# Attention of a macaron block: operands stacked by DMA, two heads in the two 64-row halves of TensorE

## What was changed

Everything outside attention stays, apart from the PSUM banks of the feed-forward and where the tiles lie in SBUF. All q and k products now come before the v products, and five of the eight v products are spread over the first two steps of the attention loop. Each normalised q and k tile is turned once, by four 128x128 transposes; the norm's weight and bias are applied by ScalarE while it leaves PSUM, and the high and low parts are stored turned (`staged`). The stacks are no longer built by GpSimd and turned by TensorE: for each "quad" (two groups of four heads) sixteen DMAs copy rows of `staged`, and constant rows from DRAM, into `ring`, 1.66 MB in a quad. The two row maxima of a group reach the ring by a small turn on TensorE, a ScalarE copy and two DMAs. Two heads lie in the two 64-row halves of `ring`, and each product of pass A and B reads one half (52 or 54 rows) and writes its own PSUM bank. The causal mask is now added in pass A too, and in both passes by products of 64 rows with the identity (32 a group in each pass, 16 a group before in all). VectorE takes the maxima with one plain reduction over PSUM for a unit of two or four heads, six a group, in place of sixteen. Passes A and B share three slots of two PSUM banks. A first part of the DMAs waits for the last q, k product, since `ring` lies over `qk_hi` and `qk_lo`.

```diff
-CON = 6
-A_UNITS = 12
-B_OPS = 6
+SCORED = 52
+SHIFTED = 54
+CON_ROWS = 10
+QUAD_DMAS = 16 * 16
...
+UNITS_A = ((3, (0,)), (3, (1,)), (2, (0,)), (2, (1,)), (1, (0, 1)), (0, (0, 1)))
+UNITS_B = ((0, (0,)), (0, (1,)), (1, (0,)), (1, (1,)), (2, (0, 1)), (3, (0, 1)))
+NU = 6
+B_OF_KC = ((0, 1), (2, 3), (4,), (5,))
 WARM = 2
...
+def place_units():
+    slot, before, last, taken = {}, {}, {}, 0
...
     for s in STEPS:
...
+        staged = [at(56192, "staged0", [P, 4, KC, S], F32R), at(88960, "staged1", [P, 4, KC, S], F32R)]
+        z = at(121728, "z", [P, ZS, D], F32)
+        vext = at(129920, "vext", [P, B, QT, H, VW], F32)
+        ring = at(147392, "ring", [P, RINGS, 2, KC, S], F32R)
...
+            def load_quad(Q):
+                b, i, p = Q // 4, Q % 4, phys_of(Q)
+                if Q == 0:
+                    sp.wait_ge(con_saved, 16)
+                    sp.wait_ge(qk_done, 2 * TILES)
+                elif Q == 2:
+                    sp.wait_ge(v_done, TILES)
+                elif Q >= RINGS:
+                    sp.wait_ge(b_filled, NU * (2 * (Q - RINGS) + 2))
+                sp.wait_ge(z_staged, TILES * (b + 1))
+                for e in range(2):
+                    heads = slice(2 * HD * i + HD * e, 2 * HD * i + HD * e + HD)
+                    for a, kinds in ((0, (0, 1, 0)), (1, (2, 2, 3))):
+                        for r, kind in enumerate(kinds):
+                            rows = slice(ROWS * e + HD * r, ROWS * e + HD * r + HD)
+                            sp.dma_start(ring[rows, p, a].bitcast(F32),
+                                         staged[b][heads, kind].bitcast(F32)).then_inc(quad_loaded[p], 16)
+                    rows = slice(ROWS * e + 3 * HD, ROWS * e + SCORED)
+                    sp.dma_start(ring[rows, p, 0].rearrange("p k s -> p (k s)").bitcast(F32),
+                                 con_rows[i, e, 0:4].bitcast(F32)).then_inc(quad_loaded[p], 16)
+                    rows = slice(ROWS * e + 3 * HD, ROWS * e + SHIFTED)
+                    sp.dma_start(ring[rows, p, 1].rearrange("p k s -> p (k s)").bitcast(F32),
+                                 con_rows[i, e, 4:CON_ROWS].bitcast(F32)).then_inc(quad_loaded[p], 16)
+            def load_shift(G):
+                p = phys_of(quad_of(G))
+                sp.wait_ge(m_taken, G + 1)
+                for e in range(2):
+                    rows = slice(ROWS * e + SCORED, ROWS * e + SHIFTED)
+                    sp.dma_start(ring[rows, p, 0, 2 * (G % 2):2 * (G % 2) + 2, :].bitcast(F32),
+                                 m_t[HD * e:HD * e + HD, G % 2, :].bitcast(F32)).then_inc(shift_loaded[G % 2], 16)
+            def attention_loads():
+                load_quad(0)
+                load_quad(1)
+                for s in range(1, NG + 1):
+                    load_shift(s - 1)
+                    if s == 1:
+                        load_quad(2)
+                    if s >= 4 and s % 2 == 0 and s // 2 + 1 < QUADS:
+                        load_quad(s // 2 + 1)
+                    if s == 11:
+                        load_piece(piece_no["gu", 1, 1])
+                        load_piece(piece_no["wd", 1, 0])
...
+            def build_halves():
+                link(nc.gpsimd.memset(ident_half[:, :], 0.0))
+                for base in (0, ROWS):
+                    link(nc.gpsimd.affine_select(out=ident_half[:, ROWS:2 * ROWS], in_=ident_half[:, ROWS:2 * ROWS],
+                                                 compare_op=ALU.not_equal, fill=1.0, base=base, pattern=[[1, ROWS]],
+                                                 channel_multiplier=-1))
+                for half, base, sign in ((after_half, 0, 1), (before_half, -ROWS, -1)):
+                    for tile, shift in ((half, base), (upper, base + (-sign * ROWS if sign > 0 else ROWS))):
+                        link(nc.gpsimd.memset(tile[:, :], 0.0))
+                        link(nc.gpsimd.affine_select(out=tile[:, :], in_=tile[:, :], compare_op=ALU.is_ge,
+                                                     fill=MASKED, base=shift, pattern=[[-sign, P]],
+                                                     channel_multiplier=sign))
+                    link(nc.gpsimd.tensor_copy(half[ROWS:P, :], upper[ROWS:P, :]))
+                nc.gpsimd.memset(upper[:, :], 0.0).then_inc(masks_ready, 1)
...
+            def z_low(n):
+                t, j = divmod(n, 2)
+                cols = slice(P * (t % QT), P * (t % QT) + P)
+                pool.wait_ge(z_hi_ready, n + 1)
+                nc.gpsimd.tensor_tensor(staged[t // QT][:, 2 * j + 1, :, cols],
+                                        y[:, 1 + n % 2, :].rearrange("p (k n) -> p k n", k=KC),
+                                        staged[t // QT][:, 2 * j, :, cols].bitcast(F32),
+                                        ALU.subtract).then_inc(z_staged, 1)
...
+            for n in range(2 * TILES):
+                t, j = divmod(n, 2)
+                act.wait_ge(z_turned, n + 1)
+                if n >= 2:
+                    act.wait_ge(z_staged, n - 1)
+                for k in range(KC):
+                    last = nc.scalar.activation(y[:, 1 + n % 2, k * P:(k + 1) * P], ps[:, z_bank(n), k * P:(k + 1) * P],
+                                                ACT.Identity, bias=wb[:, 2 * j + 1, k:k + 1],
+                                                scale=wb[:, 2 * j, k:k + 1])
+                last.then_inc(z_taken, 1)
+                act.wait_ge(z_taken, n + 1)
+                nc.scalar.activation(staged[t // QT][:, 2 * j, :, P * (t % QT):P * (t % QT) + P],
+                                     y[:, 1 + n % 2, :].rearrange("p (k n) -> p k n", k=KC),
+                                     ACT.Copy).then_inc(z_hi_ready, 1)
+            def exp(G, i):
+                kc, js = UNITS_B[i]
+                idx, w = NU * G + i, len(js) * (S - kc * P)
+                bank = 2 * slot_of_unit["B", G, i]
                 act.wait_ge(b_filled, idx + 1)
...
+            def take_shift(G):
+                act.wait_ge(m_turned, G + 1)
+                if G >= 2:
+                    act.wait_ge(shift_loaded[G % 2], 32 * (G // 2))
+                nc.scalar.activation(m_t[0:2 * HD, G % 2, :], ps[0:2 * HD, TB, 0:P], ACT.Copy).then_inc(m_taken, 1)
...
+            def take_max(G, i):
+                qt, js = UNITS_A[i]
+                bank, w = 2 * slot_of_unit["A", G, i], P * (qt + 1)
+                dve.wait_ge(a_filled, NU * G + i + 1)
+                if len(js) == 1:
+                    scores, top = ps[:, bank:bank + 2, 0:w], row_max[:, G % 2, :, js[0], qt]
+                else:
+                    scores = ps[:, bank:bank + 2, 0:2 * w].rearrange("p e (j n) -> p e j n", j=2)
+                    top = row_max[:, G % 2, :, :, qt]
+                nc.vector.tensor_reduce(top, scores, mybir.AxisListType.X, ALU.max).then_inc(max_taken, 1)
             def shift(G):
-                sq = stack_q[:, G % 3]
-                m = row_max[:, G % 2]
-                dve.wait_ge(a_emptied, maxima_taken(G, A_UNITS - 1))
-                dve.wait_ge(t_filled, fill_no["QA", 1, G] + 1)
-                link(nc.vector.tensor_copy(sq[:, :, :, 4], m))
-                nc.vector.tensor_tensor(sq[:, :, :, 5], m, sq[:, :, :, 4].bitcast(F32),
-                                        ALU.subtract).then_inc(shift_ready, 1)
-            def evacuate_k(j, G):
-                dve.wait_ge(t_filled, fill_no["K", j, G] + 1)
-                if G < 4:
-                    dve.wait_ge(k_zeroed, 2 * G + j + 1)
-                nc.vector.tensor_copy(k_t[ROWS:P, G % 4, 2 * j + 1, :],
-                                      ps[ROWS:P, fill_bank("K", j, G), :]).then_inc(t_emptied, 1)
+                m = row_max[:, G % 2].rearrange("p e j t -> p e (j t)")
+                split = mcols[:, G % 2, 0:2 * HD].rearrange("p (e l n) -> p e l n", e=2, l=2)
+                if G == 0:
+                    dve.wait_ge(mcols_zeroed, 1)
+                if G >= 2:
+                    dve.wait_ge(m_turned, G - 1)
+                dve.wait_ge(max_taken, NU * (G + 1))
+                link(nc.vector.tensor_copy(split[:, :, 0, :], m))
...
             def normalise_output(G):
-                g = G % GROUPS
+                b, i = G // GROUPS, quad_of(G) % 4
                 dve.wait_ge(o_turned, G + 1)
-                turned = ps[:, PV, :].rearrange("p (t h d) -> p t h d", t=QT, h=GH)
+                if G == GROUPS:
+                    dve.wait_ge(quad_loaded[phys_of(3)], quad_count(3))
+                turned = ps[:, TB, :].rearrange("p (t h d) -> p t h d", t=QT, h=GH)
                 link(nc.vector.reciprocal(rsum[:, :, :], turned[:, :, :, HD]))
-                dst = attn.rearrange("p t (h d) -> p t h d", d=HD)[:, :, GH * g:GH * g + GH, :]
-                for qt in range(QT):
-                    o = nc.vector.tensor_tensor(dst[:, qt], turned[:, qt, :, 0:HD],
-                                                rsum[:, qt, :].unsqueeze(2).broadcast_to([P, GH, HD]), ALU.mult)
```

(185 more changed lines are left out.)

667 lines of the change are left out of this document (263 added, 404 removed).

## What the kernel has to compute

```python
# x: (2, 512, 512) float32; D = 512, H = 32 heads of 16
x = x + 0.5 * ffn(layernorm(x))       # RMS norm, gate and up (1792 x 512), silu, down
x = x + attention(layernorm(x))
x = x + 0.5 * ffn(layernorm(x))

# attention:
qkv = clip(einsum('bsd,ed->bse', h, w_qkv), -8, 8)
q, k, v = split(qkv, 3, axis=-1)
q = layer_norm(q, q_ln_w, q_ln_b)     # over all 512 columns, then 32 heads of 16
k = layer_norm(k, k_ln_w, k_ln_b)
scores = einsum('bqhd,bkhd->bhqk', q, k) * 16 ** -0.5
scores = where(causal, scores + slope[h] * (key - query), -inf)
probs = softmax(scores)
out = einsum('bsd,ed->bse', einsum('bhqk,bkhd->bqhd', probs, v), w_out)
```

## Baseline

| what | value |
|---|---|
| time, median of 3 runs | 816.84 us (816.77 to 818.61) |
| span of the profiled execution | 815.0 us |
| PE busy, whole span | 789.0 us (97%) |
| DVE, ACT, POOL busy, whole span | 369.3, 246.1, 305.4 us |
| 350 to 400 us (inside attention): PE, DVE, ACT, POOL busy | 48.62, 38.30, 35.48, 19.39 us |
| 400 to 450 us (inside attention): PE, DVE, ACT, POOL busy | 50.00, 36.51, 34.49, 11.51 us |
| granted clock of TensorE in all slices of the page | 0.9 or more of full speed |
| DMA traffic | 33.23 MB, mean 41 GB/s |

### One profiled run, no edit

How to read it: one execution, slowest core, us unless ns; L and a number is a source line. 1 busy time by engine, 2 the same in 40 slices (tenths; PEclk the granted TensorE clock), 3 DMA queues, 4 the chain that set the end, 5 groups by cost and what they waited for, 6 DMA issues and landing times.

```text
span 815.0 us, 11270 instructions
## 1 busy us (share of the span) xinstructions
PE 789.0 (97%) x4236; PEld 605.4 (74%) x4236; DVE 369.3 (45%) x1005; ACT 246.1 (30%) x378; POOL 305.4 (37%) x349
## 2 busy tenths in 40 slices
PE   3999999999999999999999999998999999999998
PEld 2788888888887788566666666665888888888886
DVE  6422111122255888887777757774631211132111
ACT  4421210121101000367667636767422110011200
POOL 5475530165376225653131303004355540055500
PEclk9999999999999999999999999999999999999999
DMA  6122200031122200010000000001022210012011
GB/s 206 39 78 78 91 27 0 1 104 54 63 84 72 91 1 1 0 41 2 1 2 1 1 1 2 1 1 37 4 74 69 78 64 14 1 64 66 14 44 60
DMA packets 12582, 33.23 MB, mean 41 GB/s; under 512 B 1392, under 2 KB 1392, under 8 KB 12528
## 3 DMA queue, kind: packets, MB, share of 16 engines
q1 hardware_dynamic: 12528, 32.51, 12.1%
HBM read 30.41 MB, written 2.10 MB: 40 GB/s over the span
## 4 chain that ended last, share of the span: by engine, by line
PE 90%; DVE 3%; ACT 2%; issue 2%; POOL 2%; DMA 1%; SPq 0%; ACTq 0%; DVEq 0%
PE ps L998 21%; PE ps L996 21%; PE ps L997 21%; PE ps L1116 5%; PE ps L1173 5%; PE ps L1187 5%; PE ps L1210 5%; PE ps L1192 2%; PE ps L1155 1%; DMA x<-x_in 1%; PE ps L1162 1%; PE ps L1156 1%; PE ps L1015 1%; PE ps L1125 1%; POOL k_t L557 1%
## 5 line engine op out<-in xcount | busy, mean ns | idle before, releaser
L998 PE MATMUL ps<-xt_lo,gu_hi 128*128 128x512 f32 x448 | 176.5, 394 | 0.0
L996 PE MATMUL ps<-xt_hi,gu_hi 128*128 128x512 f32 x448 | 176.1, 393 | 0.2 <-issue 0.2
L997 PE MATMUL ps<-xt_hi,gu_lo 128*128 128x512 f32 x448 | 175.5, 392 | 0.0
L818 DVE TENSOR_TENSOR act_f<-ps,silu_g 128x512 f32<-128x512 f32 x56 | 38.7, 691 | 228.1 <-PE ps L998 136.2
L487 POOL TENSOR_TENSOR act_lo<-act_f,act_hi 128x512 fp32r<-128x512 f32 x56 | 72.5, 1294 | 177.0 <-ACT act_hi L609 176.5
L891 DVE CUSTOM_DVE_ANT_0 y<-ps,mask 128x128 f32<-128x128 f32 (+3 forms) x256 | 113.6, 488 | 47.7 <-PE ps L1173 46.3
L599 ACT ACTIVATE silu_g<-ps 128x512 f32<-128x512 f32 x56 | 33.5, 598 | 302.6 <-PE ps L998 302.5
L996 PEld LDWEIGHTS ps<-xt_hi,gu_hi 128*128 128x128 f32 x448 | 84.1, 188 | 19.6 <-issue 1.2
L997 PEld LDWEIGHTS ps<-xt_hi,gu_lo 128*128 128x128 f32 x448 | 84.1, 188 | 19.2
L998 PEld LDWEIGHTS ps<-xt_lo,gu_hi 128*128 128x128 f32 x448 | 84.1, 188 | 18.5
L996 PE MATMUL ps<-wd_hi,act_hi 128*128 128x512 f32 x224 | 87.7, 391 | 0.0
(11 more groups left out here) (105 smaller groups left out, 1104.6 us busy)
## 6 DMA issues: line engine op xcount, KB each, us to landing
raw<-w_gu SPq DMA_DIRECT2D x28, 512.0 KB, 3.2
raw<-w_down SPq DMA_DIRECT2D x28, 256.0 KB, 2.6
raw<-w_qkv SPq DMA_DIRECT2D x6, 512.0 KB, 3.3
x<-x_in SPq DMA_DIRECT2D x8, 256.0 KB, 7.5
out<-x SPq DMA_DIRECT2D x8, 256.0 KB, 2.0
raw<-w_out SPq DMA_DIRECT2D x2, 512.0 KB, 5.1
cq<-con_q SPq DMA_DIRECT2D x1, 384.0 KB, 5.5
ck<-con_k SPq DMA_DIRECT2D x1, 384.0 KB, 6.1
```

What stands on the lines that cost most here:

```text
L818: nc.vector.tensor_tensor(act_fs[f][:, n % 2, :], ps[:, 2 + n % 2, :], silu_gs[f][:, n % 2, :], ALU.mult).then_inc(act_f_ready, 1)
L996: nc.tensor.matmul(dst, w[0], v[0], start=first, stop=False)
L997: nc.tensor.matmul(dst, w[1], v[0], start=False, stop=False)
L998: return nc.tensor.matmul(dst, w[0], v[1], start=False, stop=last)
```

## On the chip

Change in run time: +1.2%.

The changed kernel takes 826.61 us (median of 4 runs, 823.11 to 834.47) against 817.73 us before (4 runs): a ratio of 1.012, interval 1.007 to 1.017. It is slower, by about 1%; 760 us was forecast. The four runs of the changed kernel spread over 11 us, so a difference of 8 or 9 us against them is known to some 5 us. The profiled executions last 821.3 and 815.0 us.

A forecast was written before the change was run, and what follows sets the result against it. TensorE was taken to bound attention, a group falling from 13.0 to 9.2 us: 817 - 61 (16 groups) + 8 (transposes) - 5 (filler products) + 3 (first load) = 762 us, named 760, 8 times in 10 between 732 and 790.

The forecast's parts named there:

- 3 us were put down for them: Attention's operand loads: hidden behind two groups (18 us), except the first, which the v products cover but for some 3 us.
- the rate of the copies: Loads into the ring: a quad moves 1.66 MB; at 512 KB in 3.2 us that is 10 us.
- The milder rival: Copies of 16 partitions at half the weight loads' rate, 20 us a quad, set the pace: about 785 us; no chance given.
- The prediction's sum: Whole kernel: 817 - 61 + 8 - 5 + 3 = 762 us, named as 760.
- the fills: TensorE in attention: 24.3% of a group's 13.0 us, 3.2 us a group, which the change removes.
- The two halves of the array: TensorE in passes A and B: if both halves work at the same time, 5.8 us shrink to about 2.9.
- passes A and B: TensorE's score products in attention: from 5.8 to about 2.9 us a group, if the halves overlap.
- The masks: TensorE in attention: from 16 products at 60 ns to 64; in pairs 1.9 us a group, 0.9 us more.
- an allowance of 1.0: Attention: TensorE needs 8.2 us a group; with three shared PSUM slots coupling three engines, 9.2 us was taken, an estimate.
- A step: One group in attention: 9.2 us, an estimate, 3.8 us less than before.
- the forecast gain: Attention: 3.8 us less a group, times 16, is 61 us.
- the forecast's terms: 61 us gained in attention, 8 given back for 64 transposes, some 5 saved on filler products, 3 for the first load.

## Review

### Why the prediction was wrong

**The main cause: the loads of the operands cost 46 us, and 3 us were put down for them.** The operands of two groups (a quad, 1.7 MB; eight in all, numbered from 0) are brought into their ring by sixteen copies, most of them of 16 partitions. Such a load takes 19.8 us. With four loads of all 128 partitions from DRAM in its place (2.1 MB), tiles and order the same, the kernel falls from 817.8 to 771.9 us. About 25 us of it come from quads 3 to 7 (without their loads the kernel took 801.9 in place of 826.6 us). The remaining 21 us come from the first three: TensorE stands still for 10.0 us before the first pass A and 8.0 us before pass B of the second group, and runs at a low clock around it.

**The step that failed is the rate of the copies, taken from the wrong row.** The prediction put 10 us on a quad because 512 KB of weights landed in 3.2 us. That row is a load of 128 partitions. The copies of 16 partitions moved 94 to 104 GB/s with the DMA engines 85 to 92% busy, the wide loads 376 GB/s. With half the bytes and the same number of DMAs for quads 3 to 7 the kernel took 802.6 us, as without those loads: bytes at this rate, not the count of DMAs, set the pace. The Trainium skill, page "SBUF — State Buffer", section "Door 1: The DMA port swizzle", says that DMA bandwidth depends on how many of 16 ports the partitions reach, and lists 104 GB/s for partitions 0 to 15 and 328 GB/s for all 128, at 1 MiB. By that rule, the traces agree for the copies, though they are of 128 KB each: 104 GB/s from 316 to 326 us, where they run alone. The wide loads moved more than the page lists. Copies that read DRAM and wrote the same rows reached 131 GB/s, above what the page lists for 16 partitions, and the kernel took 813.0 us in place of 826.6. Only the source differed, so the written side is not the whole of it; how the rest divides between the written side, the form of sixteen rows and the number of DMAs stays open.

**The milder rival had the right mechanism and the wrong size.** The prediction allowed that copies at half the rate, 20 us a quad, would set the pace and leave 785 us. A quad did take 20 us. But 785 us counts a load against two full steps (a step is the work of one group on TensorE). A slot of the ring comes free only when pass B of the quad three before it is done, which leaves two steps, 20.7 us, for a load that starts late behind the two copies of the maxima in the same queue. Pass A then waits 4.4, 2.0 and 2.5 us for quads 3, 4 and 5. The maxima's copies in turn stand behind a whole quad, which cost the second group's pass B 8.0 us. And the first quad can't start before the last q, k product, since the ring lies over the weights of q and k; 3 us were allowed for it and 10.0 were lost.

**The clock was left out.** Where TensorE waits for copies its granted clock falls from 2.4 to 1.2 GHz: 0.50 from 320 to 330 us, 0.67 from 360 to 380, 0.70 from 400 to 420. Filler products before four of the five long waits, and before one short one, brought 8.5 us (826.6 to 818.1) with the loads left as they were. Without the loads of quads 3 to 7 the traces differ by 20.9 us where the waits for them were 8.9 us; the other 12, an estimate by subtraction, go with the clock.

**A cost outside attention: some 8 us of tile addresses.** The new layout puts tiles of the second feed-forward at addresses that are 64 modulo 128 bytes in a partition. A 128x512 product then starts every 0.2333 us in place of 0.2267, at the same granted clock. With every such tile 64 bytes lower the kernel took 817.8 us, 8.8 less; by the traces 6.6 us of that lie in the second feed-forward. In the profiled executions before and after, the second feed-forward begins at the same time, 567 us, and this alone makes up the 6.3 us of difference. The prediction's sum has no term for the feed-forward. What the gate and up products of the first feed-forward had to gain is smaller: 0.2333 us before, 0.2289 after, 0.2267 aligned. Why the kernel before has 0.2333 there and not 0.2289 wasn't tried.

**What was right, with its size.** TensorE set the pace before, and the fills were 3.2 us a group by the chain of waits (2.9 from start to next start). The two halves of the array do overlap: two products of 512 columns take 0.34 us together, where two of pass B took 0.52 to 0.58 before and two of pass A 0.64. The Trainium skill, page "TensorEngine Tiling (Array Packing)", section "Key Properties", says that different tiles can execute weight loads and products in parallel; the trace agrees, though not to a full factor of two. So passes A and B came down to 3.7 us a group, not to 2.9; before they were 5.8 by the chain and 6.3 from start to next start, the measure of the 3.7. The masks with the waits beside them, up to 0.41 us for VectorE, take 3.2 us and not 1.9 plus an allowance of 1.0. A step with no load in its way is 10.4 us, not 9.2: 16 times 1.2 is 19 us of the forecast gain. With the copies and the addresses out of the way the kernel takes 771.9 us, near the 760 forecast, but part of this nearness is luck: 4.9 us of it were won ahead of attention, where the gate and up products of the first feed-forward end at 212.3 in place of 217.2 us. From there to the second feed-forward it is 39.7 us shorter than before, where the forecast's terms add up to 55 (61 - 8 + 5 - 3).

### What to carry to other kernels

Price a DMA by a row of the same form: copies that touch 16 partitions moved a quarter of what loads over 128 did with the DMA engines about as busy. Before moving work from an engine to DMA, compare the bytes of one buffer at that rate with the time between its release and its next use, and look at what stands behind it in the same queue. After a new memory layout, compare the start-to-start time of a product that the change doesn't touch.

### What the runs showed of the hardware that was not expected

- The start address of a tile changes TensorE's pace: products of 512 columns start every 0.2267 us when all tiles that they read lie at multiples of 128 bytes, and every 0.2333 us in the second feed-forward of the changed kernel with tiles at 64 modulo 128. Moving them by 64 bytes took 6.6 us off the second feed-forward's 254.3. The granted clock was 1.00 in both, and the durations in the records (0.39 us) don't show it; only the starts do.
- The issue of a DMA on SyncE's queue took 1.0 us on average when copies of 128 KB followed one another (0.6 us for the first three of a quad, mostly 1.2 behind them), 0.6 to 0.8 us with 64 KB, and 0.44 us when each was a wide load of 512 KB (1.76 us for four). So a long issue seems to be a sign of transfers in front of it; no run tried this by itself.
